# Two scans' last columns in one copy: the order of GpSimd's work in a fused Mamba and mixture-of-experts kernel

## The chip, the cores and the metric

The kernel runs on one core of a Trainium2 chip. The metric is the device time of one execution in microseconds (us). Before the change, three runs gave a median of 1945.08 us (1944.8 to 1946.89). Five engines work side by side, each through its own list of instructions in order, and wait for one another by semaphores: TensorE (PE; its weight loads are shown apart as PEld), VectorE (DVE), ScalarE (ACT), GpSimd (POOL) and SyncE (SP), which issues the DMAs.

## The reference, cut to what matters

The input is 4 sequences of 1024 tokens with 128 features. Three layers follow one another, each on normalised rows and each added to its input:

```
x = x + 0.5 * ffn(layernorm(x))      # 64 experts, 8 chosen per token, and a shared one
x = x + mixer(layernorm(x))          # a selective state-space layer
x = x + 0.5 * ffn(layernorm(x))      # the same experts again

# mixer: 128 channels d, 64 states n
dA  = exp(delta[..., None] * A);  dBx = delta[..., None] * B[:, :, None, :] * xs[..., None]
h_t = dA_t * h_(t-1) + dBx_t                 # per channel and state, h = 0 at a sequence's start
y_t = sum over n of h_t[d, n] * C_t[n]
out = ((y + D_skip * xs) * silu(right)) @ W_down + b_down

# ffn: routing by groups, then for every expert e and token t
out_t = sum over e of rw[t, e] * ((silu(x Wg_e) * (x Wu_e)) Wd_e), plus the shared expert
```

`rw` comes from a chain of top-k steps (the routing). The scan over time is a recurrence, so its value at the last token of a block of tokens is needed to start the next block of the same sequence.

## The kernel before, in words

**Experts.** The 4096 tokens are cut into 8 blocks of 512. A *job* is one feed-forward layer on one block; there are 16 jobs, each of 46 tiles of 128 hidden rows, so 736 *slots*. In a slot `t` PE computes the gate and up rows of a tile (six f16 matmuls, `gate_up`), ACT takes the silu of the gate rows (`silu`, L863), DVE multiplies it with the up rows (`prod`, L1019; the product is called `hid`), POOL multiplies that by the routing weights `rw` (`hidden`, L1178), and PE, some three slots later, multiplies it by the down weights (`down`). The gate and up rows and all smaller products share a ring of four PSUM banks (`RING`), so PE can start the product of a bank only when the one four places earlier was read: the up rows of slot `t+2` wait for `prod(t)`.

**Mixer.** Beside the jobs runs the mixer, block by block, from slot 66 to slot 672. The 128 x 64 states of a block are cut into 16 *macros* of four scans each (called 0 to 3 here, `c` in the code), so there are 128 macros, spread over the slots by a table (`MACRO_STARTS`): each takes 4 or 5 slots. The macros of block 0 are 0 to 15, of block 1 16 to 31, and so on. For one scan DVE makes `dbx` (L1039, for the scans 2 and 3 together L1042) and runs the scan itself (L1053) into an arena part `state`; then POOL multiplies that state by the row of C (`term`, L1189), and PE sums the four results with four column-packed matmuls (`add`, tiles `arena,fold`), in the second slot of the next macro. A sequence has two blocks. In the even blocks (0, 2, 4, 6), the first halves, `term` first copies the scan's last column into `carry` (L1187), waits for that copy, and only then multiplies in place. In the odd blocks the scans start from `carry`, and POOL copies nothing.

**Order.** All orders are written out by tables over slots. DVE does the scans 0 and 1 of a macro ahead of the product of its first slot, scan 2 behind the product of the second slot, scan 3 behind that of the third (`LATE_SCANS`). POOL has the terms at the same places: term 0 ahead of everything in the first slot, then a reciprocal square root where one is due (`newton`, L1134 to L1140), then term 1, then `hidden`; term 2 behind `hidden` of the second slot, term 3 behind that of the third.

**Routing pieces.** The 23 steps of a job's routing (`chain`, most of them L939) run on DVE in pieces; many pieces stand in a macro's first slot, right behind scan 1 and ahead of the product, others behind the product of the fourth slot. POOL waits for the end of such a piece (`keep_away`, a wait on the semaphore `vector_chain`) between term 0 and term 1 in the first slot, and ahead of `hidden` in the fourth; pieces whose steps are all in `NO_PORT` have no such wait.

**Down rows around a macro's start.** Where a macro starts, `HELD` puts the down matmuls of two slots later than usual, so that `hidden` of the last slot but one of a macro is read in the second slot of the next, just ahead of `add`.

Of the kernel before, what the change touches and what calls it, by code (L numbers as in the profile page):

```python
# [15 lines left out]
BLK = 512  # L16
# [3 lines left out]
WAYS = 4  # L20
CH = P // WAYS
SETS = STATE // WAYS
# [34 lines left out]
RING, H_RING, S_RING, U_RING, C_RING, D_RING = 4, 6, 3, 2, 2, 2  # L57
# [26 lines left out]
LATE_SCANS = {1: 2, 2: 3}  # L84
# [211 lines left out]
def macaron(nc, x_in, w_up, w_delta, w_bc, w_down, vecs_in, a_log, gate_wt, gate_bias,  # L296
            weights_in, wd_in, states_in, fold_in, eye_in, centre_in, out):
    ctx = ExitStack()
    with ctx:
# [12 lines left out]
        def part(at, k):  # L312
            return arena[:, (at + k) * BLK:(at + k + 1) * BLK]
# [3 lines left out]
        rep_delta, rep_dx = [[arena[:, (WAYS * (D_RING + U_RING) + 2 * WAYS * n + k) * BLK:  # L317
                                    (WAYS * (D_RING + U_RING) + 2 * WAYS * n + k + WAYS) * BLK] for n in range(2)]
                             for k in (0, WAYS)]
        c_row = [part(WAYS * (D_RING + U_RING + 4), k) for k in range(C_RING)]  # L320
        silu_g = sb("silu_g", [P, S_RING * BLK])
        hid = sb("hid", [P, H_RING * BLK])
# [804 lines left out]
        @block.gpsimd  # L1127
        def _(pool):
            pool.memset(eps[:, :], EPS).then_inc(s_const, 1)
            pool.memset(gscore[:, :, GROUPS:], PAD).then_inc(s_const, 1)  # L1130

            def newton(log, to, v, guessed, stepped, done, count):
                pool.wait_ge(guessed, count)
                pool.tensor_tensor(log[:, :], to[:, :], to[:, :], ALU.mult).then_inc(stepped, 1)  # L1134
                pool.wait_ge(stepped, 3 * count - 2)
                pool.tensor_tensor(log[:, :], log[:, :], v[:, :], ALU.mult).then_inc(stepped, 1)
                pool.wait_ge(stepped, 3 * count - 1)
                pool.tensor_scalar(log[:, :], log[:, :], -0.5, 1.5, ALU.mult, ALU.add).then_inc(stepped, 1)
                pool.wait_ge(stepped, 3 * count)
                pool.tensor_tensor(to[:, :], log[:, :], to[:, :], ALU.mult).then_inc(done, 1)  # L1140

            def prepare(j, step, *part):
                if step == RSTD:
                    newton(f_log, f_rstd, f_var, s_guess, s_newton, s_rstd, j + 1)
                if step == SPLIT:
                    pool.wait_ge(s_xhi, j + 1)
                    hi, lo = [xh[:, (2 * (j % 2) + k) * BLK:(2 * (j % 2) + k + 1) * BLK] for k in range(2)]
                    pool.tensor_tensor(lo, cent[:, :], hi, ALU.subtract).then_inc(s_xlo, 1)

            def mixer_step(n, step):  # L1150
                src = conv_x[:, n % 2 * BLK:(n % 2 + 1) * BLK]
                if step == LN_RSTD:
                    newton(x_log, x_rstd, x_var, m_guess, m_newton, m_rstd, n + 1)
                if step == LN_TURN:
                    if n:
                        pool.wait_ge(s_conv, 2 * n)
                    if n % 2:
                        pool.tensor_copy(left[:, 0:TAPS - 1], left[:, BLK:BLK + TAPS - 1]).then_inc(s_edge, 1)
                    else:
                        pool.memset(left[:, 0:TAPS - 1], 0.0).then_inc(s_edge, 1)  # L1160
                if step == EXPS:
                    pool.wait_ge(s_sp, n + 1)
                    pool.tensor_tensor(m_sq[:, :], m_sq[:, :], m_cent[:, :], ALU.add).then_inc(s_dl, 1)
                    pool.wait_ge(s_dl, n + 1)
                    pool.tensor_tensor(m_cent[:, :], m_sq[:, :], src, ALU.mult).then_inc(s_dx, 1)

            def gated(n):
                pool.wait_ge(s_skip, n + 1)
                pool.tensor_tensor(y_sb[:, :], y_sb[:, :], gate[:, n % 2 * BLK:(n % 2 + 1) * BLK], ALU.mult)\
                    .then_inc(s_gated, 1)  # L1170

            def hidden(t):
                j, i = divmod(t, TILES)
                h = hid[:, t % H_RING * BLK:(t % H_RING + 1) * BLK]
                pool.wait_ge(s_prod, t + 1)
                if i == SHARED_TILES:
                    pool.wait_ge(s_rw, j + 1)
                pool.tensor_tensor(h, h, rw[:, j % 2 * BLK:(j % 2 + 1) * BLK], ALU.mult).then_inc(s_hid, 1)  # L1178

            def term(u, c):  # L1180
                n, q = divmod(u, SETS)
                if c == 0:
                    pool.wait_ge(s_crow[u % C_RING], 16 * (u // C_RING + 1))
                s = state[WAYS * (u % U_RING) + c]
                pool.wait_ge(s_scan, WAYS * u + c + 1)
                if n % 2 == 0:
                    pool.tensor_copy(carry[:, q, c:c + 1], s[:, BLK - 1:BLK]).then_inc(s_kept, 1)  # L1187
                    pool.wait_ge(s_kept, (n // 2) * SETS * WAYS + WAYS * q + c + 1)
                pool.tensor_tensor(s, s, c_row[u % C_RING], ALU.mult).then_inc(s_term, 1)  # L1189

            def keep_away(j, end):

                pool.wait_ge(s_vec, j * ROUTE_STEPS + end)

            prepare(0, RSTD)
            for t in range(SLOTS):
                m, s, n_slots = IN_MACRO.get(t, (None, 0, 0))
                if m is not None and s == 0:
                    term(m, 0)
                for what in PREPARE.get(t, ()):  # L1200
                    if what[1] == RSTD:
                        prepare(*what)
                for n, step in MIXER.get(t, ()):
                    if step == LN_RSTD:
                        mixer_step(n, step)
                for j, step, *part in PREPARE.get(t, ()):
                    if step == ROUTE and part[2]:
                        keep_away(j, part[1])
                if m is not None and s == 0:
                    term(m, 1)  # L1210
                for n, step in MIXER.get(t, ()):
                    if step == CONV:
                        pool.wait_ge(s_conv, 2 * n + 2)
                for n, step in MIXER.get(t, ()):
                    if step == EXPS and n == 0:
                        mixer_step(n, step)
                if t % TILES >= SHARED_TILES:
                    hidden(t)
                for what in PREPARE.get(t, ()):
                    if what[1] != RSTD:  # L1220
                        prepare(*what)
                for n, step in MIXER.get(t, ()):
                    if step != LN_RSTD and (step != EXPS or n):
                        mixer_step(n, step)
                if t in SKIPS:
                    gated(SKIPS[t])
                if m is not None and s in LATE_SCANS:
                    term(m, LATE_SCANS[s])


_OUT = (P, TOKENS)
# [51 lines left out]
```

## Time and profile before

| | us |
|---|---|
| median of 3 runs | 1945.08 |
| profiled execution, its own time | 1946.54 |
| its span (first to last instruction) | 1944.7 |
| PE busy | 1881.9 (97%) |
| DVE busy | 1641.7 (84%) |
| POOL busy | 1630.6 (84%) |
| ACT busy | 1295.0 (67%) |

The profiled execution's own time is 1.84 us more than its span, and 1.46 us more than the median. PE's granted clock is 0.999 of full speed over the span, so no time here is a matter of the clock. PE's matmuls overlap (a record of 0.38 us is followed by the next after 0.22 us), so "97% busy" doesn't say that PE has only 3% of waiting; the waits are read from the view of waits. In that view a line reads "who, on which tile and line <- for whom: us in total, times, longest".

### The profile page before, as it was taken

To read this page: it belongs to the slowest core of one execution; us is meant where nothing else is said; L and a number is where in the kernel's file an instruction comes from. 1 tells how busy PE (TensorE), PEld (TensorE's weight loads), DVE (VectorE), ACT (ScalarE), POOL (GpSimd) and SP (SyncE) were. 2 spreads that over 40 slices of the span, in tenths; PEclk is the share of its full clock that TensorE was granted. 3 is DMA by queue.
4 is the path that set the end of the run, shared out by engine and by line. 5 is a ranking of instruction groups with operands and counts; after the bars stand their busy time and mean duration, and the time that the engine had idled before them with its cause. 6 is when DMAs were issued, how large, how long until landed. Compare 5 with 4: busy or idle time off the path is not lost. (4 is left out here: it accounts for less than half of the span.)

```text
span 1944.7 us, 25096 instructions
## 1 busy us (share of the span) xinstructions
PE 1881.9 (97%) x7752; PEld 799.4 (41%) x7752; DVE 1641.7 (84%) x2407; ACT 1295.0 (67%) x2177; POOL 1630.6 (84%) x1621
## 2 busy tenths in 40 slices
PE   9999999999999999999999999999999999999999
PEld 4443444344344443434444434444344334333444
DVE  6738899898998998989998989898999988988532
ACT  6456777777667777676776766778677667665422
POOL 3647999988798999978989899888998998889555
PEclk9999999999999999999999999999999999999999
DMA  6002002000020002000200020002000120010000
GB/s 253 1 1 76 22 23 81 24 23 22 25 73 23 28 22 77 22 23 28 77 22 23 28 76 22 23 28 76 23 22 28 28 71 28 22 28 12 1 6 6
DMA packets 30423, 72.59 MB, mean 37 GB/s; under 512 B 4688, under 2 KB 5456, under 8 KB 27856
## 3 DMA queue, kind: packets, MB, share of 16 engines
q1 hardware_dynamic: 30288, 70.98, 11.2%
q8 instruction: 61, 1.00, 0.2%
q14 instruction: 74, 0.61, 0.1%
HBM read 62.58 MB, written 8.39 MB: 36 GB/s over the span
## 5 line engine op out<-in xcount | busy, mean ns | idle before, releaser
L1178 POOL TENSOR_TENSOR hid<-hid,rw 128x512 f32<-128x512 f32 x704 | 892.4, 1281 | 155.0 <-DVE hid L1019 104.6
L863 ACT ACTIVATE silu_g<-bank 128x512 f32<-128x512 f32 x736 | 425.7, 595 | 541.7 <-PE bank L552 531.7
L552 PE MATMUL bank<-hid,wd 128*128 128x512 f32 x1472 | 740.2, 597 | 6.7 <-POOL hid L1178 6.5
L1189 POOL TENSOR_TENSOR arena<-arena 128x512 f32<-128x512 f32 x512 | 654.1, 1279 | 100.2 <-DVE arena L1053 44.8
L1019 DVE SCALAR_TENSOR_TENSOR hid<-bank,silu_g 128x512 f32<-128x512 f32 x736 | 488.1, 680 | 232.2 <-PE bank L552 140.6
L552 PE MATMUL bank<-xh,wg_high 128*128 128x512 f16 x1472 | 439.7, 380 | 15.6 <-ACT silu_g L863 11.5
L552 PE MATMUL bank<-xh,wu_high 128*128 128x512 f16 x1440 | 429.2, 380 | 25.5 <-DVE hid L1019 22.1
L552 PEld LDWEIGHTS bank<-hid,wd 128*128 128x128 f32 x1472 | 273.3, 190 | 169.5 <-issue 67.4
L1053 DVE TENSOR_TENSOR_SCAN arena<-arena,carry,bank 128x512 f32<-128x512 f32 x256 | 327.1, 1278 | 6.9
L855 ACT ACTIVATE arena<-arena,a_neg 128x512 f32<-128x512 f32 x512 | 327.2, 710 | 1.2
L1053 DVE TENSOR_TENSOR_SCAN arena<-arena,bank 128x512 f32<-128x512 f32 x256 | 311.7, 1218 | 6.6
L552 PEld LDWEIGHTS bank<-xh,wg_high 128*128 128x128 f16 x1472 | 132.3, 98 | 422.8 <-issue 282.3
L552 PE MATMUL bank<-xh,wg_low 128*128 128x512 f16 x736 | 279.2, 379 | 0.0
L552 PE MATMUL bank<-xh,wu_low 128*128 128x512 f16 x720 | 272.9, 379 | 0.0
L552 PEld LDWEIGHTS bank<-xh,wu_high 128*128 128x128 f16 x1440 | 135.3, 98 | 209.2 <-DVE hid L1019 54.1
L1039 DVE TENSOR_TENSOR bank<-bank,arena 128x512 f32<-128x512 f32 x256 | 178.4, 697 | 29.4 <-PE bank L552 23.5
L887 ACT ACT_TABLE_LOAD x132 | 169.4, 1283 | 2.4
L905 ACT ACT_TABLE_LOAD x132 | 169.4, 1283 | 2.3
L1042 DVE TENSOR_TENSOR bank<-bank,arena 128x1024 f32<-128x1024 f32 x128 | 156.5, 1222 | 0.1
L552 PE MATMUL bank<-arena,fold 128*32 128x512 f32 x1024 | 136.4, 605 | 0.0
L552 PEld LDWEIGHTS bank<-xh,wg_low 128*128 128x128 f16 x736 | 72.1, 98 | 87.1 <-issue 0.3
L552 PEld LDWEIGHTS bank<-xh,wu_low 128*128 128x128 f16 x720 | 70.5, 98 | 85.1 <-issue 0.3
(114 smaller groups left out, 923.3 us busy)
## 6 DMA issues: line engine op xcount, KB each, us to landing
arena<-bc_rows SPq DMA_DIRECT2D x128, 256.0 KB, 3.5
arena<-delta_rows SPq DMA_DIRECT2D x8, 1024.0 KB, 5.5
arena<-dx_rows SPq DMA_DIRECT2D x8, 1024.0 KB, 7.5
arena<-weights_in SPq DMA_DIRECT2D x11, 512.0 KB, 11.7
wd<-wd_in SPq DMA_DIRECT2D x2, 1472.0 KB, 13.1
delta_rows<-m_sq SPq DMA_DIRECT2D x32, 64.0 KB, 1.7
dx_rows<-m_cent SPq DMA_DIRECT2D x32, 64.0 KB, 1.7
bc_rows<-bc_sb SPq DMA_DIRECT2D x8, 256.0 KB, 2.0
```

The lines of the kernel that those rows point to most:

```text
L552: return pe.matmul(dst, lhsT, rhs, start=start, stop=stop)
L855: act.activation(decay[WAYS * (u % D_RING) + c], rep[n % 2][c], ACT.Exp, scale=a_neg[:, c * SETS + q:c * SETS + q + 1]).then_inc(s_dec, 1)
L863: act.activation(silu_g[to, t % S_RING * BLK:(t % S_RING + 1) * BLK], bank[of, at(("g", t)), :], ACT.Silu, scale=1.0 / WS).then_inc(s_silu, 1)
L887: act.preload_act_table_set("natural_log_exp_and_others")
L905: act.preload_act_table_set("silu_and_others")
L1019: dve.scalar_tensor_tensor(hid[rows, t % H_RING * BLK:(t % H_RING + 1) * BLK], bank[rows, at(("g" if both else "u", t)), :], 1.0 / WS if i ...
L1039: dve.tensor_tensor(INFLOW, SPREAD, rep[n % 2][WAYS + c], ALU.mult).then_inc(s_dbx, 1)
L1042: dve.tensor_tensor(bank[:, 6:8, :], SPREAD.unsqueeze(1).broadcast_to([P, 2, BLK]), pair, ALU.mult)\
L1053: dve.tensor_tensor_scan(state[WAYS * (u % U_RING) + c], decay[WAYS * (u % D_RING) + c], INFLOW if c < WAYS - 1 else SPREAD, carry[:, q, c ...
L1178: pool.tensor_tensor(h, h, rw[:, j % 2 * BLK:(j % 2 + 1) * BLK], ALU.mult).then_inc(s_hid, 1)
L1189: pool.tensor_tensor(s, s, c_row[u % C_RING], ALU.mult).then_inc(s_term, 1)
```

## The change

In even blocks POOL's term 0 waits for scan 1 too, copies the last columns of the states 0 and 1 with one instruction of two columns (a strided view of the arena, `states_of`), and multiplies state 0; term 1 follows at its old place without a copy. Terms 2 and 3 both stand behind `hidden` of the third slot, with one copy of two columns ahead of them. Odd blocks keep their order. No other engine's list is changed; line numbers behind L319 move by 3, and those behind L1188 by more.

```diff
+        def states_of(u):
+            at = (WAYS * D_RING + WAYS * (u % U_RING)) * BLK
+            return arena[:, at:at + WAYS * BLK].rearrange("p (c t) -> p c t", c=WAYS)
...
                 s = state[WAYS * (u % U_RING) + c]
                 pool.wait_ge(s_scan, WAYS * u + c + 1)
                 if n % 2 == 0:
-                    pool.tensor_copy(carry[:, q, c:c + 1], s[:, BLK - 1:BLK]).then_inc(s_kept, 1)
-                    pool.wait_ge(s_kept, (n // 2) * SETS * WAYS + WAYS * q + c + 1)
+                    if c % 2 == 0:
+                        ends = states_of(u)[:, c:c + 2, BLK - 1]
+                        pool.wait_ge(s_scan, WAYS * u + c + 2)
+                        pool.tensor_copy(carry[:, q, c:c + 2], ends).then_inc(s_kept, 2)
+                    pool.wait_ge(s_kept, (n // 2) * SETS * WAYS + WAYS * q + c // 2 * 2 + 2)
                 pool.tensor_tensor(s, s, c_row[u % C_RING], ALU.mult).then_inc(s_term, 1)
...
-                if m is not None and s in LATE_SCANS:
-                    term(m, LATE_SCANS[s])
+                if m is not None and s in LATE_SCANS and (s == 2 or m // SETS % 2):
+                    for c in (LATE_SCANS[s],) if m // SETS % 2 else (2, 3):
+                        term(m, c)
```

POOL's list at macro 5 of block 0, which has five slots and a routing piece behind scan 1. L1187 is the copy, L1189 the multiply of a term, L1178 `hidden`; `scan_done`, `carry_kept`, `vector_chain` and `product_ready` are the semaphores of the scans, the copies, the routing steps and DVE's products. Before:

```order
L1187 COPY carry<-arena 128x1 [waits scan_done,c_row_loaded1]
L1189 TENSOR_TENSOR arena<-arena 128x512 [waits carry_kept]
L1187 COPY carry<-arena 128x1 [waits scan_done,vector_chain]
L1189 TENSOR_TENSOR arena<-arena 128x512 [waits carry_kept]
L1178 TENSOR_TENSOR hid<-hid,rw 128x512 [waits product_ready] x2
L1187 COPY carry<-arena 128x1 [waits scan_done]
L1189 TENSOR_TENSOR arena<-arena 128x512 [waits carry_kept]
L1178 TENSOR_TENSOR hid<-hid,rw 128x512 [waits product_ready]
L1187 COPY carry<-arena 128x1 [waits scan_done]
L1189 TENSOR_TENSOR arena<-arena 128x512 [waits carry_kept]
```

The same macro of the changed kernel (L1193 is the copy, L1195 the multiply, L1181 `hidden`):

```order
L1193 COPY carry<-arena 128x2 [waits scan_done,c_row_loaded1]
L1195 TENSOR_TENSOR arena<-arena 128x512 [waits carry_kept]
L1195 TENSOR_TENSOR arena<-arena 128x512 [waits carry_kept,scan_done,vector_chain]
L1181 TENSOR_TENSOR hid<-hid,rw 128x512 [waits product_ready] x3
L1193 COPY carry<-arena 128x2 [waits scan_done]
L1195 TENSOR_TENSOR arena<-arena 128x512 [waits carry_kept]
L1195 TENSOR_TENSOR arena<-arena 128x512 [waits carry_kept,scan_done]
```

Four copies became two, the first multiply stands behind the second scan, and the `hidden` that stood between terms 2 and 3 stands ahead of both.

POOL's list at macro 4, where a reciprocal square root (`f_log`, `f_rstd`) is due between term 0 and term 1. Before:

```order
L1187 COPY carry<-arena 128x1 [waits scan_done,c_row_loaded0]
L1189 TENSOR_TENSOR arena<-arena 128x512 [waits carry_kept]
L1134 TENSOR_TENSOR f_log<-f_rstd 128x4 [waits rstd_guessed]
L1136 TENSOR_TENSOR f_log<-f_log,f_var 128x4 [waits newton_step]
L1138 TENSOR_SCALAR f_log<-f_log 128x4 [waits newton_step]
L1140 TENSOR_TENSOR f_rstd<-f_log,f_rstd 128x4 [waits newton_step]
L1187 COPY carry<-arena 128x1 [waits scan_done]
```

The same place of the changed kernel:

```order
L1193 COPY carry<-arena 128x2 [waits scan_done,c_row_loaded0]
L1195 TENSOR_TENSOR arena<-arena 128x512 [waits carry_kept]
L1137 TENSOR_TENSOR f_log<-f_rstd 128x4 [waits rstd_guessed]
L1139 TENSOR_TENSOR f_log<-f_log,f_var 128x4 [waits newton_step]
L1141 TENSOR_SCALAR f_log<-f_log 128x4 [waits newton_step]
L1143 TENSOR_TENSOR f_rstd<-f_log,f_rstd 128x4 [waits newton_step]
L1195 TENSOR_TENSOR arena<-arena 128x512 [waits carry_kept,scan_done]
```

The four small instructions keep their place in the list, but the multiply ahead of them now waits for scan 1.

## Rows read from the trace of the kernel before

**Rows 1.** The page: busy time of PE to POOL; the chain that ended last.

```profile
PE 1881.9 (97%) x7752; PEld 799.4 (41%) x7752; DVE 1641.7 (84%) x2407; ACT 1295.0 (67%) x2177; POOL 1630.6 (84%) x1621
PE 14%; DVE 2%; issue 1%; ACT 0%; DVEq 0%
```

**Rows 2.** Blocks 2, 3: us, busy PE, PEld, DVE, ACT, POOL, clock, DMA share, GB/s.

```profile
571.70:774.70 203.00, 197.59 (x832) 83.73 (x831) 184.40 (x255) 150.52 (x256) 187.32 (x216) 1.00 0.12 37
774.70:979.00 204.30, 198.77 (x834) 84.53 (x833) 190.14 (x276) 146.16 (x248) 180.60 (x159) 1.00 0.12 36
```

**Rows 3.** POOL by line: busy us, mean ns of one, idle before <- releasers.

```profile
L1187 POOL COPY carry<-arena 128x1 f32<-128x1 f32 x256 | 50.0, 195 | 39.8 <-DVE arena L1053 19.0 <-DVE route L939 12.1 <-DMA arena<-bc_rows 5.5
L1158 POOL COPY left<-left 128x2 f32<-128x2 f32 x4 | 0.8, 190 | 0.0
```

**Rows 4.** Waits of the whole run: us in total, times, longest.

```profile
PE bank L552 <- DVE hid L1019: 26.1, 37, 1.8
PE bank L552 <- POOL hid L1178: 6.5, 8, 1.6
DVE hid L1019 <- PE bank L552: 140.6, 95, 4.1
```

**Rows 5.** PE's timeline (start, us, what, [idle before <- releaser]): down rows late by POOL.

```profile
184.94 1.12 PE L552 MATMUL bank<-hid,wd 128*128 128x512 f32 x2 [0.63 <-POOL hid L1178]
...
336.20 1.12 PE L552 MATMUL bank<-hid,wd 128*128 128x512 f32 x2 [0.26 <-POOL hid L1178]
...
1152.42 1.12 PE L552 MATMUL bank<-hid,wd 128*128 128x512 f32 x2 [1.57 <-POOL hid L1178]
...
1199.86 1.13 PE L552 MATMUL bank<-hid,wd 128*128 128x512 f32 x2 [0.34 <-POOL hid L1178]
...
1561.10 1.12 PE L552 MATMUL bank<-hid,wd 128*128 128x512 f32 x2 [1.57 <-POOL hid L1178]
```

**Rows 6.** POOL's timeline, end of macro 76: copy, term 3, the late `hidden`.

```profile
1149.61 0.19 POOL L1187 COPY carry<-arena 128x1 f32<-128x1 f32 x1
1149.88 1.27 POOL L1189 TENSOR_TENSOR arena<-arena 128x512 f32<-128x512 f32 x1
1151.10 1.27 POOL L1178 TENSOR_TENSOR hid<-hid,rw 128x512 f32<-128x512 f32 x1
```

**Rows 7.** Timelines of DVE, then POOL, around macro 6's scan 1 and routing piece.

```profile
245.53 1.22 DVE L1053 TENSOR_TENSOR_SCAN arena<-arena,bank 128x512 f32<-128x512 f32 x1
246.67 0.72 DVE L939 TENSOR_TENSOR route<-route 128x64 f32<-128x64 f32 x3
247.86 0.69 DVE L1019 SCALAR_TENSOR_TENSOR hid<-bank,silu_g 128x512 f32<-128x512 f32 x1 [0.47 <-ACT silu_g L863]
...
245.16 1.28 POOL L1189 TENSOR_TENSOR arena<-arena 128x512 f32<-128x512 f32 x1
247.45 0.18 POOL L1187 COPY carry<-arena 128x1 f32<-128x1 f32 x1 [1.01 <-DVE route L939]
```

**Rows 8.** The same in macro 98: DVE, POOL, then PE's wait for the product.

```profile
1415.57 2.46 DVE L939 TENSOR_TENSOR route<-route 128x64 f32<-128x64 f32 x4
...
1414.97 1.27 POOL L1178 TENSOR_TENSOR hid<-hid,rw 128x512 f32<-128x512 f32 x1
1416.18 0.18 POOL L1187 COPY carry<-arena 128x1 f32<-128x1 f32 x1
1416.45 1.27 POOL L1189 TENSOR_TENSOR arena<-arena 128x512 f32<-128x512 f32 x1
...
1418.69 0.61 PE L552 MATMUL bank<-xh,wu_high 128*128 128x512 f16 x2 [0.75 <-DVE hid L1019]
```

**Rows 9.** L939 by tile: shortest/median/longest ns, first and last start.

```profile
L939 DVE TENSOR_TENSOR route<-route x176: 191/227/1423, 12.9 to 1833.9; 128x64 f32<-128x64 f32 x64, 128x32 f32<-128x32 f32 x64, 128x128 f32<-128x128 f32 x32, 128x256 f32<-128x256 f32 x16
L939 DVE TENSOR_TENSOR route<-route,gate_b_sb x16: 398/550/1435, 12.5 to 1825.9; 128x256 f32<-128x256 f32 x16
```

**Rows 10.** DVE's timeline, macro 104: the first step of its routing piece.

```profile
1496.75 0.98 DVE L939 TENSOR_TENSOR route<-route,gate_b_sb 128x256 f32<-128x256 f32 x1
```

## The prediction, made before the changed kernel was run

> **What bounds the kernel now.** I read the page first. PE is busy 97% of the span, and the chain that ended last gives PE 14% of it and DVE 2%, all others about nothing [rows 1]: what POOL does matters only where PE, or DVE on PE's behalf, waits for it. Then the table by block, since the change touches the even blocks alone. An even block and the odd one behind it take 203.0 and 204.3 us, though POOL is busy 187.3 us in the one and 180.6 in the other [rows 2]; the copies aren't what sets a block's length. Then the waits of the whole run: PE waits 6.5 us in 8 places for a `hidden` of POOL, and 26.1 us in 37 places for a product of DVE [rows 4]. So POOL's list is worth a few us at most, and DVE's, which shares something with POOL as seen below, about as much again. A measurement of this kernel tells 0.2% (3.9 us) from no change.
>
> The sum is made against the profiled execution: span 1944.7 us and 1.84 us around it, 1946.54 us, which is 1.46 us above the median of 1945.08. I forecast the median as 1945.08 plus the net change.
>
> **Part 1: fewer copies.** 256 copies of 195 ns, 50.0 us in all, become 128 of two columns each. Such a copy of two columns (though of neighbouring ones) took 190 ns [rows 3], so I take 195 again; a strided one that cost twice as much would add 128 x 0.2 = 25 us to POOL in places where it mostly waits, and one that cost nothing would save as much. From the start of a copy to the start of its multiply POOL loses 0.27 us (1149.61 to 1149.88, [rows 6]). 128 copies fewer give back 128 x 0.27 = 34.6 us of POOL's time, 0.54 us per even macro. Beside PE's work this is nothing, except where a `hidden` comes late. Such places are in [rows 5]: 0.63 us (macro 0), 0.26 (macro 12), 1.57 (macro 76), 0.34 (macro 81, an odd block that inherits the lateness of block 4) and 1.57 (macro 108); the other three of the eight lie outside the even blocks or behind another wait. In macro 76 POOL goes from copy to multiply to the late `hidden` without idling [rows 6], so two copies fewer bring it forward by 0.54 us: -0.54 there, in macro 108 and in macro 0, and -0.34 in macro 81. In macro 12 POOL was early, so that its first multiply now starts later than before (part 2); I take +0.3. Together -1.7 us, with the bounds -4.4 (all five gone: 0.63 + 0.26 + 1.57 + 0.34 + 1.57) and +1.
>
> **Part 2: the first term waits for the second scan.** Where POOL isn't behind, term 0 was done while DVE made scan 1: in macro 6 it ran from 245.16 to 246.44, and scan 1 ended at 246.75 [rows 7]. Now it starts at about scan 1's end. What is queued behind it: the square root's four small instructions, term 1, and `hidden` of the first slots. The pair then ends about 1.2 us later than before, one multiply from start to start (1149.88 to 1151.10, [rows 6]), less 0.27 for the copy. `hidden` of the first two slots comes later by that; PE reads them two slots on, and `hidden` of the third slot comes earlier, as it no longer stands behind term 2. For the square root ScalarE waits, which is busy 67% [rows 1]. I cost both at nothing; without that cover it would be some 1 us at a handful of macros. SP loads the next C row behind term 3, which ends where it did; nothing.
>
> **Part 3: where the first multiply now lands.** This is the term that I weigh most. Behind scan 1 DVE runs a routing piece in 32 of the 64 even macros, with the product of the first slot behind it. In macro 6 POOL's multiply was over when the piece began: three steps took 0.72 us, and POOL waited 1.01 us for their end [rows 7]. In macro 98 POOL was late: a `hidden` until 1416.24 and a term's multiply from 1416.45 to 1417.72 stood beside four steps, which took 2.46 us [rows 8] in place of 4 x 0.227 = 0.91 [rows 9]. So a routing step of two SBUF operands stands still until POOL's instruction ends. Of the 1.55 us lost, 1416.24 - (1415.57 + 0.23) = 0.44 go to the `hidden`, and 1.1 to the multiply; a shorter overlap in macro 104 cost the first step 0.98 - 0.40 = 0.58 us [rows 9, 10]. I take 1.0 us for a multiply that starts beside a piece. The bounds are 0 (DVE always gets in first) and 1.27, a whole multiply.
>
> The Trainium skill (SBUF — State Buffer, "Who interferes with whom") says that a Vector instruction with two SBUF inputs and a GpSimd instruction that reads SBUF share a read port, and that whoever issues first keeps it for the whole instruction. Rows 8 agree that the loser stands still. By that rule a step that comes second would lose up to the whole 1.27 us, and the sum below would be some 2.4 us higher.
>
> In 9 of the 32 macros POOL was already behind at scan 1's end, as in macro 98, and the collision is there today; POOL arrives earlier by a copy or two, which I take as -1.2 us in four of them. In the other 23 the new order brings the collision, unless the piece has but one or two such steps: DVE goes from scan to step without a semaphore and is first, then POOL's copy, then at most the second step. By the table of pieces 14 have a step that comes late enough. Some lose time today (macro 104: 0.58), so the added DVE time is 8.7 us in 14 pieces. How much reaches PE is read from its next use of the bank, the up rows two slots on: in macro 98 it waits 0.75 us for the product [rows 8], which is the pattern of such a direct wait. Counted over PE's timeline, it waits so in seven of the 14 (+2.5 us together; in macro 6 DVE had idled 0.47 us ahead of the product, [rows 7], so 0.5 of 1.0 remains), in three PE has 0.3 to 0.5 us in hand (+1.5), in four 0.4 us or more (nothing). In one two-step piece the collision goes (-0.3). That is +3.7 - 1.2 = +2.5 us.
>
> **Part 4: terms 2 and 3 in a row.** In the fourth slot of 16 even macros stands another piece, behind the product. Today it meets a `hidden` and then term 3; now it meets terms 2 and 3. Both are multiplies of the same length, and the time that POOL is busy behind scan 3 is alike, so I take +0.5 us, between -2 and +5 (16 x 0.3).
>
> **The sum:** -1.7 + 2.5 + 0.5 = +1.3 us, 1945.08 + 1.3 = 1946.4 us.
>
> **The rivals.**
>
> *POOL's relief passes in full.* Every late `hidden` of [rows 5] falls into place and DVE gets in ahead of POOL at most pieces: -4.4 - 0.5, 1940 us. For it: 34.6 us less POOL work, POOL at 92% in an even block [rows 2], and DVE idles 140.6 us for PE [rows 4], so it would follow a faster PE. Against: in macros 76 and 108 the two copies are a third of the wait, and the odd blocks, without any copy, are no shorter.
>
> *The routing pieces decide: slower.* The place is the head of a macro with a routing piece in an even block, the price a multiply of 1.0 to 1.27 us between DVE's scan 1 and the product for which PE waits. With 14 pieces unabsorbed and no help in the late nine it is 14 x 0.7 on average, less part 1: +8 us, 1953 us. It decides from the point where over 0.4 us per piece reaches PE (14 x 0.4 = 5.6, less 1.7). For it: PE waits 26.1 us for products today. Against: seven of the pieces have something in hand.
>
> *The fourth `hidden` comes late.* Behind scan 3 POOL now has a copy, two multiplies and then that `hidden`: 0.27 + 3 x 1.22 = 3.9 us in place of 0.27 + 2 x 1.22 = 2.7. It is read just ahead of `add`. If PE then waited 1.2 us in six five-slot macros, +7, 1952 us. Against it: a POOL that is behind takes the same time for both orders, and one that is not has mostly over 1 us left.
>
> **How the numbers follow.** The forecast, parts that offset one another, 0.47; POOL's relief in full 0.23; the routing pieces 0.24; the fourth `hidden` 0.06. The likeliest case's own range is 1943 to 1949. The range that should hold the time 8 times in 10 reaches to both sides' times, 1939.5 to 1954. Over 0.2% faster (below 1941.2): 0.23. Over 0.2% slower (above 1949.0): 0.30. Within: 0.47.
>
> **What would show it.** Part 1: in the profile after, 128 copies of 128x2 at about 195 ns, POOL busy some 25 us less, and the waits of PE for `hidden` in macros 76 and 108 near 1.0 us in place of 1.57. Part 2: POOL's wait for a scan ahead of the copy grows, its wait for routing steps between term 0 and term 1 shrinks. Part 3: in macro 6 the piece of three steps takes about 1.7 us in place of 0.72, and the median of the routing steps' times rises; PE's wait for products grows by some 3 us. If the steps keep their times, part 3 is wrong and the time goes to the faster rival; if PE's wait for `hidden` in a macro's second slot grows, the third rival holds. The prediction as a whole is wrong outside 1941.2 to 1949.

## The result and the profile after

The changed kernel took 1951.45 us (median of 16 runs, 1947.7 to 1952.94), the kernel before 1946.57 in the same session (16 runs, 1944.26 to 1949.1): a ratio of 1.0022, 95% interval 1.0015 to 1.0028 (the medians alone give 1.0025). So it is slower by 4.9 us, just beyond what such a measurement tells from no change. One run of the kernel before, of the 78 made beside the experiments, took 8996 us and is left out throughout. The time lies in the range given (1939.5 to 1954), but not between 1941.2 and 1949, outside of which the prediction called itself wrong.

The page of the profiled execution (span 1950.5 us), answering to [rows 1]:

```profile
PE 1885.1 (97%) x7752; PEld 801.0 (41%) x7752; DVE 1643.0 (84%) x2407; ACT 1294.9 (66%) x2177; POOL 1607.2 (82%) x1493
PE 14%; DVE 2%; issue 0%; ACT 0%; DVEq 0%
```

Blocks 2 and 3, with the columns of [rows 2]:

```profile
572.80:777.10 204.30, 197.97 (x832) 83.68 (x831) 185.35 (x255) 150.40 (x256) 181.64 (x185) 1.00 0.12 37
777.10:981.70 204.60, 198.90 (x834) 84.35 (x833) 190.42 (x276) 146.16 (x248) 180.47 (x158) 1.00 0.11 36
```

POOL lost 23.4 us of work, 5.7 of it in block 2, and that block is 1.3 us longer than it was. POOL's copies by line, as in [rows 3]:

```profile
L1193 POOL COPY carry<-arena 128x2 f32<-128x2 f32 x128 | 25.8, 202 | 58.6 <-DVE arena L1056 49.3 <-DMA arena<-bc_rows 5.6 <-DVE route L942 3.7
```

The waits of the whole run, as in [rows 4] (us in total, times, longest):

```profile
PE bank L555 <- DVE hid L1022: 28.8, 39, 1.9
PE bank L555 <- POOL hid L1181: 6.7, 8, 1.2
```

128 copies took 202 ns each, so 24.2 us of copying went. PE's waits for products rose by 2.7 us, those for `hidden`, which were to shrink, by 0.2. All waits of PE in that view add up to 61.3 us, against 58.4 before. The view leaves out waits under 0.15 us; what that hides is said further down. POOL's idle time ahead of a copy, put down to a scan, rose from 19.0 us [rows 3] to 49.3: the new wait.

The down rows of [rows 5] again (start, us, what, [idle before <- releaser]); the one of macro 81 has no wait any more:

```profile
186.29 0.70 PE L555 MATMUL bank<-hid,wd 128*128 128x512 f32 x1 [1.03 <-POOL hid L1181]
...
337.57 0.70 PE L555 MATMUL bank<-hid,wd 128*128 128x512 f32 x1 [0.97 <-POOL hid L1181]
...
1155.45 0.70 PE L555 MATMUL bank<-hid,wd 128*128 128x512 f32 x1 [1.19 <-POOL hid L1181]
...
1567.36 0.70 PE L555 MATMUL bank<-hid,wd 128*128 128x512 f32 x1 [1.17 <-POOL hid L1181]
```

Late ones came earlier (1.57 to 1.19 and 1.17, 0.34 to none), early ones later (0.63 to 1.03, 0.26 to 0.97): -1.12 and +1.11 us, together nothing. The four stand at macros 0, 12, 76 and 108.

Where the products' delay comes from is seen in macro 66. First the third step of DVE's routing piece behind scan 1, as it was in the kernel before:

```profile
1012.11 0.22 DVE L939 TENSOR_TENSOR gscore<-route 128x32 f32<-128x32 f32 x1
```

Now the changed kernel, DVE, POOL and then PE:

```profile
1015.29 0.50 DVE L942 TENSOR_TENSOR route<-route 128x32 f32<-128x32 f32 x2
1015.82 1.31 DVE L942 TENSOR_TENSOR gscore<-route 128x32 f32<-128x32 f32 x1
...
1015.53 0.19 POOL L1193 COPY carry<-arena 128x2 f32<-128x2 f32 x1 [1.90 <-DVE arena L1056]
1015.79 1.27 POOL L1195 TENSOR_TENSOR arena<-arena 128x512 f32<-128x512 f32 x1
...
1017.79 0.60 PE L555 MATMUL bank<-xh,wu_high 128*128 128x512 f16 x2 [0.77 <-DVE hid L1022]
```

POOL waits 1.90 us for scan 1, copies, and begins the multiply at 1015.79, 0.03 us ahead of DVE's third step. That step takes 1.31 us in place of 0.22, and PE waits 0.77 us where it had no wait before. The Trainium skill (SBUF — State Buffer, "Who interferes with whom") has the loser of the shared read port stand still for the whole of the other's instruction; here the step ended at 1017.13, 0.07 us behind the multiply's end at 1017.06, and lost 1.31 - 0.22 = 1.09 of the multiply's 1.27 us, which is near that and not quite the whole.

Macro 6, in which the prediction looked for this, shows why not all pieces suffer (DVE, then POOL, as in [rows 7]):

```profile
246.80 0.72 DVE L942 TENSOR_TENSOR route<-route 128x64 f32<-128x64 f32 x3
...
247.04 0.26 POOL L1193 COPY carry<-arena 128x2 f32<-128x2 f32 x1 [2.57 <-DVE arena L1056]
247.38 2.51 POOL L1195 TENSOR_TENSOR arena<-arena 128x512 f32<-128x512 f32 x2
```

The copy takes POOL until 247.30, and the multiply starts at 247.38; the three steps, 0.24 us each, were through but for the rest of the last. They kept their 0.72 us.

Last, macro 99, with a new loss behind it. The step that collides, in the kernel before:

```profile
1432.03 0.19 DVE L939 TENSOR_TENSOR route<-gscore,route 128x32 f32<-128x32 f32 x1
```

In the changed kernel, with PE's wait behind it:

```profile
1435.07 1.16 DVE L942 TENSOR_TENSOR route<-gscore,route 128x32 f32<-128x32 f32 x1
...
1436.88 0.96 PE L555 MATMUL bank<-xh,wu_high 128*128 128x512 f16 x2 [1.90 <-DVE hid L1022]
```

Three stretches there (columns as in [rows 2]; PE's granted clock is the third from the end):

```profile
1433.00:1437.00 4.00, 2.10 (x13) 0.48 (x13) 3.93 (x13) 1.75 (x4) 2.03 (x6) 1.00 0.00 2
1437.00:1440.00 3.00, 3.00 (x6) 1.13 (x5) 2.97 (x4) 1.28 (x4) 3.00 (x4) 0.50 0.02 5
1440.00:1443.00 3.00, 3.00 (x18) 1.88 (x17) 2.74 (x6) 1.12 (x2) 2.92 (x4) 0.93 0.00 0
```

PE waited 1.90 us (0.94 before), and then its clock was granted at 0.50, the lower of its two levels (1.2 of 2.4 GHz), for 3.4 us: some 1.7 us lost on top of the wait. Such a stretch at the lower clock is called a fall below. The execution of before has one too, in macro 84:

```profile
1242.00:1246.00 4.00, 3.76 (x9) 1.46 (x10) 3.96 (x6) 1.99 (x11) 4.00 (x4) 0.61 0.00 0
```

So, against what the part on the profile before says, some time there was a matter of the clock: this fall of 3.4 us stands for some 1.7 us of the 1946.54, more than the 1.46 us by which that execution was above its median. The changed kernel's execution has the same fall and that in macro 99.

### The profile page after: what moved, and what is told of

It reads as the page before. It is cut to its first block and busy times, and to the rows that moved or that the text cites. A ratio compares the mean times of both kernels' runs of the same rounds, so it can differ in the third digit from the quotient of the medians.

```text
span 1950.5 us, 25192 instructions
## 1 busy us (share of the span) xinstructions
PE 1885.1 (97%) x7752; PEld 801.0 (41%) x7752; DVE 1643.0 (84%) x2407; ACT 1294.9 (66%) x2177; POOL 1607.2 (82%) x1493
## 5 line engine op out<-in xcount | busy, mean ns | idle before, releaser
L1181 POOL TENSOR_TENSOR hid<-hid,rw 128x512 f32<-128x512 f32 x704 | 888.9, 1278 | 166.5 <-DVE hid L1022 114.6
L1195 POOL TENSOR_TENSOR arena<-arena 128x512 f32<-128x512 f32 x512 | 650.1, 1279 | 96.5 <-DVE arena L1056 44.5
```

## The experiments

The theory at the start (theory 1): the wait moves the multiply of term 0 from beside scan 1 into the routing piece behind it; products come late, PE waits, and now and then its clock falls. A *guarded* piece is one whose end POOL waits for (`keep_away`); 32 of the 64 even macros have one behind scan 1. The rivals: the late `hidden` behind the second pair (2), the copies as such (3). All medians below stand against runs of the kernel before on the same chip. An execution's mean granted clock, given to three places, tells whether falls happened in it: of 77 runs of the kernel before whose clock is recorded, 35 were at 1.000 and took 1944.5 to 1946.0 us, the others up to 1950.6.

| kernel | median us | ratio to before, 95% | executions at a clock of 1.000 | PE waits: product / hidden, us |
|---|---|---|---|---|
| before | | | 35 of 77: 1944.5 to 1946.0 | 26.1 / 6.5 |
| changed | 1951.45 | 1.0022 (1.0015 to 1.0028) | 2 of 16: 1947.7, 1948.7 | 28.8 / 6.7 |
| first pair | 1953.06 | 1.0027 (1.0016 to 1.0039) | 3 of 8: 1948.4 to 1948.6 | 28.9 / 6.8 |
| second pair | 1946.95 | 1.0005 (0.9995 to 1.0014) | 9 of 11: 1946.2 to 1947.0 | 26.6 / 6.3 |
| changed, piece first | 1948.89 | 1.0008 (0.9998 to 1.0018) | 3 of 11: 1942.8 to 1943.9 | 20.9 / 7.9 |
| wait alone | 1956.81 | 1.0058 (1.0046 to 1.0071) | 1 of 5: 1954.5 | 30.8 / 8.9 |
| first pair, piece first | 1952.91 | 1.0032 (1.0020 to 1.0045) | none of 5; 1950.7 at 0.998 | 21.7 / 8.2 |
| the same, guarded macros only | 1948.98 | 1.0014 (1.0005 to 1.0022) | none of 11; 5 at 0.999: 1947.2 to 1948.8 | 21.3 / 7.8 |
| single copies, piece first | 1949.69 | 1.0020 (1.0010 to 1.0031) | none of 8; 4 at 0.999: 1947.9 to 1949.7 | 21.1 / 7.8 |
| odd blocks too | 1952.53 | 1.0036 (1.0023 to 1.0049) | 1 of 5: 1951.5 | 21.9 / 9.7 |
| no copies (work left out) | 1934.64 | 0.9933 (0.9921 to 0.9946) | 1 of 5: 1932.1 | 18.1 / 3.2 |
| both pairs, guarded macros | 1945.46 | 0.9990 (0.9982 to 0.9999) | none of 11; 4 at 0.999: 1942.3 to 1943.6 | 20.2 / 7.3 |
| changed, piece first, filled | 1945.22 | 0.9989 (0.9980 to 0.9998) | 3 of 11: 1943.3 to 1943.9 | 18.8 / 7.9 |
| both pairs, guarded, filled | 1942.83 | 0.9978 (0.9969 to 0.9987) | 1 of 11: 1941.7 | 18.5 / 7.3 |

**The first pair alone**, and **the second pair alone.** In `term`, the joint copy of the change only where `c // 2` is 0 (for the second pair 1); the other terms copy singly, at their old places:

```diff
                 if n % 2 == 0:
-                    if c % 2 == 0:
+                    if c // 2 in (0,):
...
+                    else:
+                        pool.tensor_copy(carry[:, q, c:c + 1], s[:, BLK - 1:BLK]).then_inc(s_kept, 1)
```

> Terms 0 and 1 alone share one copy behind scan 1 and are multiplied in a row; terms 2 and 3 stay at their old places with a copy each. Theory 1 (the multiply of term 0, which now begins where scan 1 ends, holds up the VectorE routing steps that lie there, products come late, TensorE waits, and once its clock falls): all of the loss stays, 4 to 6 us above the kernel before, and the VectorE time of the routing steps in even blocks is again near 89.3 us instead of 86.7. Theory 2 (the second pair and the fourth hidden piece, late behind scan 3, cost the time): 0 to 1.5 us above the kernel before.

> Terms 2 and 3 alone share one copy behind scan 3 and are multiplied in a row; terms 0 and 1 as before. Theory 1: no loss, between 1.5 us below and 0.5 us above the kernel before, routing steps of the even blocks near 86.7 us. Theory 2: 3.5 to 5 us above the kernel before, with more TensorE waits on hidden pieces of GpSimd.

The first pair has all of the loss: its median is 7.3 us above the kernel before, more than theory 1 said, as 5 of 8 executions have falls, and at a clock of 1.000 it is 3.7 us. The second pair alone can't be told from no change in its median, and theory 2 falls as the main cause; the 1.2 us lie between the ranges of both theories, and at a clock of 1.000 the second pair costs some 2 us. The routing steps of the even blocks, 87.9 and 91.7 us, were not the 89.3 and 86.7 expected, as that sum also holds pieces elsewhere. The steps between scan 1 and the product alone took 57.7 us with the first pair and 55.0 with the second, against 53.9 before and 57.8 changed. The distance from scan 1's end to the product's start, summed over the 64 even macros, is 63.1 us before, 68.8 changed, 69.2 with the first pair, 62.7 with the second. (The 62, 68.4 and 73.5 us of an expectation below come from a count that takes the next slot's product where the product starts in the scan's last 0.08 us; it is 4 to 6 us too high for every kernel.)

The two runs also say which pair moved the late `hidden` of macro 0. PE's row there, first pair, then second:

```profile
185.41 0.70 PE L555 MATMUL bank<-hid,wd 128*128 128x512 f32 x1 [0.62 <-POOL hid L1181]
...
186.32 0.70 PE L555 MATMUL bank<-hid,wd 128*128 128x512 f32 x1 [1.04 <-POOL hid L1181]
```

It was 0.63 before and 1.03 changed, so it is the second pair's doing. POOL in the changed kernel:

```profile
180.85 1.27 POOL L1181 TENSOR_TENSOR hid<-hid,rw 128x512 f32<-128x512 f32 x1 [0.82 <-DVE denom L977]
```

The third slot of macro 0 has a guarded piece ahead of its `hidden`. Before, term 2 stood ahead of that guard and filled the wait; now POOL idles 0.82 us, and terms 2 and 3 follow. Macro 12 is the other way round: 1.24 us with the first pair and no wait with the second, so there the wait for scan 1 is the cause.

**The piece first.** The changed kernel; POOL waits for the guarded piece between the copy and the multiply of term 0:

```diff
+                if n % 2 == 0 and c == 0:
+                    for j, step, *part in PREPARE.get(macro_start(u), ()):
+                        if step == ROUTE and part[2]:
+                            pool.wait_ge(s_vec, j * ROUTE_STEPS + part[1])
                 pool.tensor_tensor(s, s, c_row[u % C_RING], ALU.mult).then_inc(s_term, 1)
```

> The changed kernel, and in even blocks GpSimd waits between the copy and the multiply of term 0 until the routing piece behind scan 1 has ended. Theory 1: the loss goes, 0 to 2.5 us below the kernel before, since VectorE's routing steps are no longer stretched; the routing steps of the even blocks fall to 86 us or less. Theory 2 (GpSimd starts too late): GpSimd is later still, so 6 us or more above the kernel before.

Macro 99 in this kernel (DVE's step, POOL, PE):

```profile
1433.92 0.19 DVE L942 TENSOR_TENSOR route<-gscore,route 128x32 f32<-128x32 f32 x1
...
1434.26 1.27 POOL L1199 TENSOR_TENSOR arena<-arena 128x512 f32<-128x512 f32 x1 [0.57 <-DVE route L942]
...
1434.78 0.60 PE L555 MATMUL bank<-xh,wu_high 128*128 128x512 f16 x2
```

The step is back at 0.19 us, and PE's idle time there is too short to be listed. In all PE waits 20.9 us for products in place of 28.8, less than in the kernel before (26.1), whose multiply ran into some of the pieces too. The sum from scan 1 to the product is 57.4 us, the routing steps of the even blocks 77.2, those between scan 1 and the product 43.8. At a clock of 1.000 it takes 1943 us, 5 less than the changed kernel, though POOL is later (7.9 us of PE's waits for `hidden`). That is the collision's price, and theory 1 as far as it goes. The median, 1948.9, missed the expectation: 8 of 11 executions were at 0.996 or 0.997. In the profiled one most of it is lost in macro 55. PE's rows there:

```profile
871.23 0.60 PE L555 MATMUL bank<-xh,wg_high 128*128 128x512 f16 x2 [1.16 <-ACT silu_g L866]
871.67 0.38 PE L555 MATMUL bank<-xh,wg_low 128*128 128x512 f16 x1
873.30 0.80 PE L555 MATMUL bank<-xh,wu_high 128*128 128x512 f16 x2 [1.25 <-DVE hid L1022]
```

The stretches around them:

```profile
869.00:873.00 4.00, 1.89 (x12) 0.37 (x11) 3.83 (x8) 3.55 (x6) 1.54 (x2) 1.00 0.00 0
873.00:877.00 4.00, 3.70 (x6) 1.21 (x7) 3.96 (x6) 0.29 (x1) 4.00 (x4) 0.57 0.00 0
877.00:881.00 4.00, 4.00 (x9) 1.29 (x8) 1.15 (x2) 0.60 (x1) 3.11 (x3) 0.57 0.00 0
```

Two waits close together, 1.16 and 1.25 us, and behind them a clock of 0.50 for 6.8 us. The same place in the kernel before:

```profile
869.00:873.00 4.00, 1.59 (x12) 0.33 (x5) 3.83 (x9) 3.42 (x5) 1.99 (x2) 1.00 0.00 0
873.00:877.00 4.00, 4.00 (x14) 1.55 (x13) 3.96 (x5) 0.53 (x1) 4.00 (x4) 1.00 0.00 0
```

The same waits stood there, without a fall. So such a hole (two waits close together, or a long one) makes a fall possible and not certain; in which executions it comes stays open.

**The wait alone.** The kernel before, where term 0 waits for scan 1 ahead of its own copy:

```diff
                 if n % 2 == 0:
+                    if c == 0:
+                        pool.wait_ge(s_scan, WAYS * u + 2)
                     pool.tensor_copy(carry[:, q, c:c + 1], s[:, BLK - 1:BLK]).then_inc(s_kept, 1)
```

> The kernel before, with its copy of each scan's column and its order, but in even blocks term 0 waits for scan 1. Theory 1 (the moment at which term 0's multiply begins is what costs): 4 to 7 us above the kernel before, as much as the whole change or a little more. Theory 3 (the joint copies themselves cost, by their form or by what they free): within 1 us of the kernel before.

1956.81 us: more than either theory had. Theory 3 falls, but theory 1 is too small as well. POOL has two copies behind scan 1 here. The pair ends 3.92 us behind scan 1 (mean of the 64 even macros; 3.06 before, 3.44 changed), and PE waits 8.9 us for `hidden` in 12 places, one of them in macro 12's wake:

```profile
339.32 0.70 PE L552 MATMUL bank<-hid,wd 128*128 128x512 f32 x1 [1.49 <-POOL hid L1178]
```

It was 0.26 before. So the wait costs some 10 us at a clock of 1.000 (one execution, 1954.5 against 1944.8), by collisions and by POOL's lateness together, and joining the first two copies gives some 6 of them back (1948.5 with the first pair joint). A count that goes by the starts of PE's matmuls, without the time of falls, tells the two apart: against the kernel before, the up rows that wait for a product come 6.9 us later in sum, the down rows that wait for a `hidden` 3.4. The joint copy repays a wait that it needs itself.

**Where the guard stands.** The next four ask whether the order with the piece first is worth it without the second pair, with a copy for each scan, and only where a piece is. The first is the first pair with the lines of the piece-first kernel. In the second only macros with a guarded piece have the new order, in the third they copy singly ahead of the guard. Behind the last line stands the single copy of the kernel before:

```diff
+                piece = [j * ROUTE_STEPS + part[1] for j, step, *part in PREPARE.get(macro_start(u), ())
+                         if step == ROUTE and part[2]]
+                if n % 2 == 0 and piece and c < 2:
+                    if c == 0:
+                        pool.wait_ge(s_scan, WAYS * u + 2)
+                        pool.tensor_copy(carry[:, q, 0:2], states_of(u)[:, 0:2, BLK - 1]).then_inc(s_kept, 2)
+                        pool.wait_ge(s_vec, piece[0])
+                    pool.wait_ge(s_kept, (n // 2) * SETS * WAYS + WAYS * q + 2)
+                elif n % 2 == 0:
...
```

The fourth adds, for the odd blocks, `elif piece and c == 0: pool.wait_ge(s_vec, piece[0])`.

> Terms 0 and 1 share one copy behind scan 1, GpSimd waits behind that copy for the guarded routing piece, and only then multiplies both; terms 2 and 3 as in the kernel before. Theory 1 (a multiply of term 0 beside the routing piece is what costs, and in the kernel before a part of it lay there too): in executions at a mean granted clock of 1.000 about 1941 us (1943.1 of the changed kernel with the piece first, less the 2.0 that the second pair cost alone), against 1944.8 of the kernel before; the product in even blocks some 62 us (sum of 64 macros) behind scan 1's end, as against 68.4 and 73.5. Rival (the second pair's cost does not add up with the first's): 1943 or more. Falls of the clock add 2 to 6 us in the executions that have them.

> The joint copy, the wait for the piece and the multiplies in a row only in the 32 macros of even blocks that have a guarded routing piece; in the other macros all as in the kernel before. Theory 1: at a clock of 1.000 1939 to 1941 us, at least 1 us below the same pair in all even macros, since GpSimd is not made late where there is nothing to keep away from. Rival (a late GpSimd costs nothing): the same as with the pair in all of them, within 0.5 us.

> As the one before, but with one copy behind each scan in place of the joint one: in the 32 guarded macros GpSimd copies behind scan 0, copies behind scan 1, waits for the piece, and multiplies twice. Theory 1 (what pays is where the guard stands): within 1 us of the joint copy at a clock of 1.000. Rival (the joint copy itself pays): 2 us or more above it.

> As the one before, and in the odd blocks, which have no copies, GpSimd waits for the guarded piece ahead of the multiply of term 0 instead of behind it. Theory 1: the routing steps of the odd blocks get shorter too (80.8 us of VectorE time before), and the time falls by another 1 to 3 us at a clock of 1.000. Rival (GpSimd's lateness decides there): 1 us or more above the kernel without it.

Theory 1 missed the time in three of these and held in the third; in the first and the fourth the rival's range came true. Products came earlier as expected (56.7, 54.6, 54.3 and 55.9 us behind scan 1 in sum, against 63.1 before), and yet each kernel is slower than before by its median: 1952.91, 1948.98, 1949.69, 1952.53. Two things eat the gain. The first is the late `hidden`. PE's listed waits for it grow from 6.5 to 8.2, 7.8, 7.8 and 9.7 us, since a guarded POOL starts its pair later (1.0 us behind scan 1's end at the median in the first of them, 0.27 us ahead of it before), but the list shows less than half of it. Counted by the starts of PE's matmuls as above, the down rows come 4.0, 4.3, 4.3 and 7.3 us later and the up rows 4.0, 4.3, 4.6 and 3.1 us earlier: the one takes about all that the other gives, and more in the last. The second is the clock: nearly all executions have falls, and the profiled one of the first has three, of 6.8, 3.4 and 3.4 us, which at half the clock cost up to 6.8 us. The third is within 1 us of the second, as expected: with the guard in place it matters little how the first two are copied. In the odd blocks the guard made the routing steps longer (80.8 to 82.8 us), not shorter. So an early piece is worth something only while POOL has time to give.

**No copies.** The bound on the whole idea; `carry` is set to zero once at the start:

```diff
-                if n % 2 == 0:
-                    pool.tensor_copy(carry[:, q, c:c + 1], s[:, BLK - 1:BLK]).then_inc(s_kept, 1)
-                    pool.wait_ge(s_kept, (n // 2) * SETS * WAYS + WAYS * q + c + 1)
                 pool.tensor_tensor(s, s, c_row[u % C_RING], ALU.mult).then_inc(s_term, 1)
```

> The kernel before with all 256 copies of scans' last columns left out (the odd blocks' scans then start from a column of zeros, so this part of the computation is missing): the bound on what fewer copies can give. Theory A (GpSimd's late hidden pieces are what the copies cost): its 50 us of copies gone, TensorE's waits on hidden pieces fall from 6.1 us to under 3, and at a clock of 1.000 the time is 1939 to 1942 us against 1944.8. Theory B (an earlier multiply just meets another VectorE step, as the runs on the guard let suspect): TensorE's waits in all change by less than 1.5 us, 1943.5 to 1946 us.

```profile
PE bank L552 <- DVE hid L1019: 18.1, 28, 1.8
PE bank L552 <- POOL hid L1179: 3.2, 5, 0.9
```

1934.64 us, below both expectations. Most of it is not `hidden` (-3.3 us listed, -5.0 by the starts) but the products (-8.0 listed, -8.9 by the starts): term 0's multiply starts 1.16 us ahead of scan 1's end on average (0.18 before), so that it is over when the piece begins. This is the direction in which a multiply has to move, and the change moved it the other way: it starts 0.69 us behind scan 1's end.

**Both pairs with the guard, and holes filled.** The second pair joint as in the change, the first joint and guarded only where a piece is. And, on the piece-first kernel, four more matmuls of the kind that starts the group between the two waits of macros 55 and 84:

```diff
                     wh, wl = [half[:, i * P:(i + 1) * P] for half in w]
+                    if name == "g" and t in (328, 465):
+                        for _ in range(4):
+                            mm(dst, wh, hi)
                     mm(dst, wh, hi, True, False)
```

> Both pairs joint as in the change, the first only in the 32 macros with a guarded routing piece and there with the piece first; terms 0 and 1 of the other even macros as before. If earlier terms 0 and 1 in the unguarded macros help as they did in the kernel without the second pair (0.9 us less waiting of TensorE): waits near 52 us in all, 1942 us at a clock of 1.000. If which steps meet is decided anew by every shift: anywhere from 52 to 55 us of waits, 1942 to 1945 us.

> The changed kernel with the piece first, and in macros 55 and 84, where TensorE waits 1.16 us for ScalarE and soon after 1.25 or 0.86 us for VectorE, the first matmul of the group between the two waits is issued four times more, so that the second wait is filled with work. Theory (the granted clock falls behind such holes, and the falls are what lifts the median of that kernel from 1943 to 1949): no fall in macros 55 and 84, the clock at 0.998 or more in most executions, a median of 1943 to 1946 us. Rival (the clock falls whatever TensorE did, or the extra matmuls delay what follows): clock and median as without them, 1948 us or more.

The first is 1945.46 us, with 0.7 us less waiting for products and 0.6 less for `hidden` than with the first pair joint in all even macros (changed, piece first). All its waits are 54.1 us, on the side of the second expectation, and at a clock of 0.999 it takes 1942.3 to 1943.6 us, which leaves the two undecided. By its interval it is just below the kernel before. With the guard the second pair pays (some 5 us against the kernel without it at 0.999), though alone it cost 2; it may be that saving POOL a copy is worth something just where POOL was made late, but no run here isolates that. The fill did what the theory said (macro 55, PE's rows):

```profile
870.63 1.47 PE L555 MATMUL bank<-xh,wg_high 128*128 128x512 f16 x6 [1.17 <-ACT silu_g L869]
871.94 0.38 PE L555 MATMUL bank<-xh,wg_low 128*128 128x512 f16 x1
872.70 0.60 PE L555 MATMUL bank<-xh,wu_high 128*128 128x512 f16 x2 [0.38 <-DVE hid L1025]
```

And the stretches:

```profile
870.00:874.00 4.00, 2.98 (x12) 1.11 (x12) 3.90 (x8) 2.27 (x4) 2.26 (x3) 1.00 0.00 0
874.00:878.00 4.00, 4.00 (x13) 1.65 (x12) 3.96 (x6) 0.78 (x2) 4.00 (x4) 1.00 0.00 0
```

The second wait is 0.38 us in place of 1.25, ScalarE and VectorE were not held up, and no execution is below 0.998 where 8 of 11 had been: 1945.22 us in place of 1948.89 (on two chips, on which the kernel before took 1945.94 and 1945.75). What is left in its profile are falls behind a late `hidden`: macro 76's, a wait of 1.87 us, and macro 108's.

> Both pairs joint with the piece first, the first pair only in the guarded macros, and the second waits of macros 55 and 84 filled with four more matmuls each: the two parts that gained, together. Theory (waits and falls of the clock add up): the waits near 50 us in all, no fall in macros 55 and 84, a median of 1941.5 to 1944 us, 0.1 to 0.2% under the kernel before. Rival (the filled waits shift the meetings and the gain of the one is lost): 1945 us or more.

1942.83 us, 0.9978 (0.9969 to 0.9987): by the ratios the two add up (0.9990 and 0.9989 alone), though the intervals overlap. The waits are 52.7 us, not near 50. It is the one kernel with all of the computation that is faster than before by over 0.2%. Nine of its 11 executions are at a clock of 0.999, one is at 1.000.

## Why the prediction was right or wrong

**Part 1** was right on the copies (202 ns for 195, POOL 23.4 us less busy for 25) and wrong on the late `hidden`: by the listed waits 0.0 us for -1.7. Macros 76, 81 and 108 moved as said, two of them by less (-0.38, -0.34, -0.40 for -0.54, -0.34, -0.54). The step that failed is macros 0 and 12: +0.40 for -0.54, and +0.71 for +0.3. In macro 12 POOL was early, and the wait made it late by more than was taken. In macro 0 it was the second pair, whose terms now stand behind a guard. That is the lateness of the third rival, at one place, and for another reason than the rival gave.

**Part 2** cost the wait at nothing, and this step failed. Alone the wait costs some 10 us at full clock, two thirds of it by part 3's collisions and a third by a late `hidden`. "PE reads them two slots on" was the cover; with the wait alone it had run out in a dozen places. The square root behind term 0 was costed at nothing too; ScalarE waited 1.6 us for it in macro 99, which did not show on PE there.

**Part 3** had the mechanism, its place and its price per multiply: 1.0 us predicted, 1.09 in macro 66 and 0.97 in macro 99. In 15 macros the product came later behind scan 1 by over 0.15 us, 9.7 us together (14 pieces and 8.7 us said), in 11 of them by a stretched step. But it named macro 6, whose short steps slip through ahead of the multiply, and products came earlier by 4.1 us in 11 macros, not by 1.2 in four. PE's listed waits for products rose by 2.7 us, where the part said +2.5 and the last part "some 3 us"; by the starts of its matmuls PE lost 4.2, so its share was set too low.

**Part 4**, +0.5 us, is within its bounds of -2 and +5: the second pair alone cost 1.2 us by the medians, some 2 us at full clock, and from the first pair to the whole change the medians (of two sessions) show -1.6 us. Whether the pieces in the fourth slot did it stays open: the routing steps outside the stretch from scan 1 to the product took 36.7 us with the second pair alone, against 32.8 before, but 31.6 in the changed kernel.

**The sum** was +1.3 us, the measurement +4.9. The two profiled executions are 5.7 us apart. By the starts of PE's matmuls these are +4.2 for the products (parts 3 and 4 said +3.0), -0.6 for `hidden` (part 1 said -1.7), +0.4 for all else, and +1.7 for the second fall. So parts 1 and 3 were each over 1 us too hopeful, and a term that no part had comes on top: PE's clock falls behind long waits, and the changed kernel has more of them. 14 of its 16 executions were below a clock of 1.000, against 42 of 77 before; at 1.000 the two kernels are some 3 us apart (two executions after), which leaves some 2 of the 4.9 to falls. Slower by over 0.2% had been given 0.30. The rival that came closest, the routing pieces at 1953 us, was near for another reason: PE's share of the pieces was not over 0.4 us each (4.2 us on 14 pieces), and the falls made up the rest. POOL's relief in full did not come: of the five late places one went, two grew.

## What to carry to other kernels

A copy that is joined has to wait for the later of its sources: price the wait first, alone, at every consumer that had been early, and only then the copies saved. Where two engines share a read port, ask not only how much work goes but to which side of the other engine's steps the rest moves; here the way out was a guard in a new place, not fewer instructions. On an engine busy 97%, a hole of two near waits costs more than its length if the clock falls behind it, and a few redundant matmuls that fill it can be worth more than the change. And a list of waits with a lower limit can miss half of a cost that comes in many small parts: compare the starts of the same instructions in both kernels.

## What the runs showed of the hardware

PE's granted clock fell to 0.50 behind a single wait of 1.90 us (macro 99) and behind 1.16 and 1.25 us with 0.8 us of work between them (macro 55), and stayed there 3.4 us in the one and 6.8 in the other. The same holes in other executions of the same program went without a fall: the piece-first kernel took 1942.8 to 1943.9 us at a clock of 1.000 and 1948.6 to 1949.8 at 0.996 or 0.997. A VectorE step with two SBUF operands took 1.31 us in place of 0.22 beside a GpSimd multiply that began 0.03 us ahead of it (macro 66), and steps that began ahead of the multiply kept their time (macro 6). A strided copy of two columns took 202 ns where one column took 195, so the second column cost 7 ns.
